# A fourth bank of decays, twice as many weighings on VectorE, and a LayerNorm one batch earlier in a decoder kernel

### Which function is being tuned?

```python
dt = softplus(ts @ W_dt.T + b_dt)          # 8 x 128 x 1024
A = -exp(A_log)                            # 1024 x 16
def step(state, inp):                      # over the 128 positions
    dt_t, B_t, C_t, u_t = inp
    dA = exp(dt_t[..., None] * A)          # the decays
    state = state * dA + (dt_t * u_t)[..., None] * B_t[:, None, :]
    y = einsum('bdn,bn->bd', state, C_t)   # states weighed by C
    return state, y
y = (ys + x * D) * silu(gate)
x = layernorm(x + y @ W_out.T)             # "stage 0" LayerNorm, one per batch
...
corr = ifft(fft(q) * conj(fft(k))).real    # autocorrelation, per head channel
w, idx = top_k(corr, 9); w = softmax(w)
x = layernorm(x + sum_i w_i * v[min(idx_i + pos, L - 1)])   # "stage 1"
```

### What does the change do?

The decays use a fourth PSUM bank (bank 5) up to scan 167, that is round 83, and three from then on. The first column of every batch in bank 5 is zeroed ahead of the loop, and the first output projection waits for scan 167. The weighing of c = 1 is on VectorE in rounds 2, 6, 10, ... and no longer in rounds 3, 11, 19, ...; there it is one multiplication of 512 columns with a broadcast C and no longer two of 256. The stage 0 LayerNorm's first half of batch 7 moves from the head of loop turn 5 to the end of turn 4.

```diff
+WIDE = 2 * (OUT_AT - 2)
...
-        dA = psum[:, 0:3 * HT].rearrange("p (s t) -> p s t", s=3)
...
+        def decay_slot(i):
+            return (0, 1, 2, 5)[i % 4] if i < WIDE else i % 3
+        def decay_free(i):
+            return max([0] + [j + 1 for j in range(i) if decay_slot(j) == decay_slot(i)])
 
         def by_dve(k, c):
-            return c == 1 and k % 8 == 3
+            return c == 1 and k % 4 == 2
 
         def weighed(k, c):
             if by_dve(k, c):
-                return S.h_dve, k // 8 + 1
-            return S.h_act, 2 * k - (k + 4) // 8 + c + 1
+                return S.h_dve, k // 4 + 1
+            return S.h_act, 2 * k - (k + 1) // 4 + c + 1
...
                         pe.wait_ge(S.y_done, MD)
+                        pe.wait_ge(S.scan_done, WIDE)
...
+            act.wait_ge(S.dt_base, 2 * MD)
+            av(bank[5][:, :].rearrange("p (s t) -> p s t", t=L)[:, :, 0:1], zeros[:, 0:HB].unsqueeze(2), ACT.Identity)
...
-                if i >= 3:
-                    act.wait_ge(S.scan_done, i - 2)
+                if decay_free(i):
+                    act.wait_ge(S.scan_done, decay_free(i))
-                av(dA[:, i % 3, :].rearrange("p (b t) -> p b t", b=HB)[:, :, 1:],
+                av(bank[decay_slot(i)][:, :].rearrange("p (b t) -> p b t", b=HB)[:, :, 1:],
...
-                for b in range(2, HB):
-                    last = v.tensor_scalar(hTs[:, k % 2, b, :, :], hT[:, 1, b % 2, :, :],
-                                           ssmC[:, k // (MP * NS), b, k % NS:k % NS + 1], None, ALU.mult)
-                last.then_inc(S.h_dve, 1)
+                cn = ssmC[:, k // (MP * NS), 2:HB, k % NS:k % NS + 1].to_broadcast([P, 2, 2 * P])
+                v.tensor_tensor(hTs[:, k % 2, 2:HB, :, :].rearrange("p b e d -> p b (e d)"),
+                                hT[:, 1, :, :, :].rearrange("p b e d -> p b (e d)"), cn, ALU.mult).then_inc(S.h_dve, 1)
...
-                v.tensor_tensor_scan(hst[:, i % 4, :], dA[:, i % 3, :], bu[:, (k // NG * 2 + e) % 4, k % NG, :], 0.0,
+                v.tensor_tensor_scan(hst[:, i % 4, :], bank[decay_slot(i)][:, :], bu[:, (k // NG * 2 + e) % 4, k % NG, :], 0.0,
...
                 if b == 5:
                     ln_b(1, 3)
-                    out_ln(7)
                     x_ln(4)
...
                 if b + 1 < B:
                     topk(b + 1)
+                if b == 4:
+                    out_ln(7)
```

### What did one profiled run look like?

The page is one execution under the profiler, slowest core; times in us unless marked ns, Lnnn a source line. Parts: engine busy times, 40 slices in busy tenths (PEclk is TensorE's granted clock), DMA queues, the critical chain, the costliest instruction groups (busy, mean ns, idle before and its releaser), DMA issues.

```text
span 1426.8 us, 18327 instructions
## 1 busy us (share of the span) xinstructions
PE 1298.7 (91%) x6432; PEld 934.1 (65%) x6432; DVE 923.0 (65%) x1690; ACT 741.7 (52%) x1438; POOL 646.1 (45%) x471
## 2 busy tenths in 40 slices
PE   7996888788889889989999997999999899999996
PEld 5875666566667654444655553788888787877874
DVE  4775888888889877885534434644444465555566
ACT  5589998999989831121222222544444444444341
POOL 4139988888878702215511102633333344333221
PEclk9997999999999999998999996999999999999998
DMA  5002200030000060012000000322221122121110
GB/s 173 8 25 88 90 1 1 31 148 1 1 1 1 1 180 15 15 52 96 8 23 16 0 15 22 111 75 67 67 74 65 54 74 75 66 68 60 52 52 30
DMA packets 29642, 71.46 MB, mean 50 GB/s; under 512 B 3408, under 2 KB 3664, under 8 KB 27632
## 3 DMA queue, kind: packets, MB, share of 16 engines
q1 hardware_dynamic: 29552, 70.30, 14.8%
HBM read 68.12 MB, written 2.16 MB: 49 GB/s over the span
## 4 chain that ended last, share of the span: by engine, by line
PE 66%; ACT 14%; DVE 11%; issue 5%; POOL 1%; DMA 1%; SPq 1%; DVEq 0%; POOLq 0%; ACTq 0%
PE psum L485 9%; PE psum L487 9%; PE psum L486 9%; ACT arena L942 8%; ACT psum L942 5%; PE psum L890 4%; PE psum L560 4%; PE psum L760 4%; PE psum L917 4%; PE psum L754 3%; PE psum L585 3%; DVE arena L1639 3%; PE psum L574 3%; PE psum L654 2%; PE psum L909 2%
## 5 line engine op out<-in xcount | busy, mean ns | idle before, releaser
L1639 DVE TENSOR_TENSOR_SCAN arena<-psum,arena 128x512 f32<-128x512 f32 x256 | 298.5, 1209 | 59.2 <-ACT psum L942 59.2
L1370 POOL TENSOR_TENSOR arena<-arena 128x1024 f32<-128x1024 f32 x128 | 300.4, 2368 | 51.1 <-DVE arena L1639 50.3
L1306 POOL TENSOR_TENSOR w_split<-arena,w_split 128x512 fp32r<-128x512 f32 x128 | 168.0, 1331 | 310.7 <-ACT w_split L942 310.7
L560 PE MATMUL psum<-prm,arena 128*128 128x128 f32 x1024 | 168.0, 292 | 70.7 <-DVE arena L1639 38.7
L942 ACT ACTIVATE arena<-psum,ssmC 128x256 f32<-128x256 f32 x480 | 193.6, 516 | 38.5 <-PE psum L560 38.5
L560 PEld LDWEIGHTS psum<-prm,arena 128*128 128x128 f32 x1024 | 116.7, 146 | 138.2 <-DVE arena L1639 66.8
L942 ACT ACTIVATE arena<-psum 128x512 f32<-128x512 f32 (+2 forms) x164 | 92.2, 574 | 172.6 <-PE psum L760 53.7
L942 ACT ACTIVATE arena<-arena 128x512 f32<-128x512 f32 (+2 forms) x86 | 64.1, 749 | 224.6 <-DVE arena L1905 223.7
L942 ACT ACTIVATE psum<-arena,amat 128x508 f32<-128x508 f32 x256 | 173.9, 748 | 0.7 <-DVE arena L1639 0.5
L942 ACT ACTIVATE arena<-psum,prm 128x512 f32<-128x512 f32 (+1 forms) x130 | 90.4, 707 | 140.1 <-PE psum L487 75.6
L574 PE MATMUL psum<-prm,arena 128*128 128x128 f32 x1024 | 139.0, 280 | 0.1
(11 more groups left out here) (225 smaller groups left out, 2416.3 us busy)
## 6 DMA issues: line engine op xcount, KB each, us to landing
arena<-wq SPq DMA_DIRECT2D x64, 256.0 KB, 2.5
arena<-wo SPq DMA_DIRECT2D x64, 256.0 KB, 2.8
arena<-bc_scratch SPq DMA_DIRECT2D x8, 1024.0 KB, 4.6
arena<-win SPq DMA_DIRECT2D x16, 256.0 KB, 4.0
arena<-xT SPq DMA_DIRECT2D x8, 256.0 KB, 6.2
x_tok<-xtok SPq DMA_DIRECT2D x1, 2048.0 KB, 10.6
arena<-wout SPq DMA_DIRECT2D x8, 256.0 KB, 5.7
arena<-ctxtok SPq DMA_DIRECT2D x1, 2048.0 KB, 7.9
```

The source lines that it names most:

```text
L560: last = nc.tensor.transpose(hT[:, c, b % 2, e, :], hst[:, (2 * k + e) % 4, b * L:(b + 1) * L], ident)
L1306: gp.tensor_tensor(out_, whole, hi.bitcast(F32), ALU.subtract).then_inc(done, 1)
L1370: gp.tensor_tensor(bu[:, i % 4, :, :], dtu[:, (2 * j + e) % 4, :].unsqueeze(1).to_broadcast([P, NG, HT]), Brep[:, q * NG:(q + 1) * NG, :], ...
L1639: v.tensor_tensor_scan(hst[:, i % 4, :], dA[:, i % 3, :], bu[:, (k // NG * 2 + e) % 4, k % NG, :], 0.0, ALU.mult, ALU.add).then_inc(S.scan ...
```

### How long did it take before?

| what | before |
|---|---|
| median of 3 runs | 1429.25 us (1425.19 to 1431.75) |
| the profiled execution, its time and its span | 1428.63 us, 1426.8 us |
| busy over the span: TensorE, VectorE, ScalarE, GpSimd | 1298.7, 923.0, 741.7, 646.1 us |
| recurrence, first to last scan | 134.3 to 507.5 us |
| busy from 300 to 400 us: TensorE, VectorE, ScalarE, GpSimd | 84.19, 86.68, 92.11, 87.15 us |
| ScalarE idle from 134 to 511 us, waiting for turned states / for a scan to free a decay bank | 38.5 / 0.5 us |
| VectorE's four instructions of the stage 0 LayerNorm of batch 7 (614.52 to 616.25) | 1.73 us |

### Faster or slower?

New time over old: 0.9952, so close to no change.

The changed kernel takes 1422.61 us (median of 11 runs, 1418.47 to 1426.7), the kernel before 1429.25 (1425.19 to 1432.09): a ratio of 0.9952, 95% interval 0.9935 to 0.9969, so 6.9 us less, with 4.4 to 9.3 as the interval. The profiled execution took 1422.61 us and has a span of 1420.8.

A forecast was written before the change was run, and what follows sets the result against it. In the recurrence ScalarE and VectorE bound each other. Added weighings plus 2.5 us, hidden skip scaling minus 4 and the moved LayerNorm minus 1.7 give about -3 us, from 1429.25 to 1426, range 1416 to 1432.

The forecast's parts named there:

- Added weighings cost and don't save: Recurrence: sixteen pairs of rounds with VectorE weighing become 32, each some 0.31 us dearer than two plain rounds; plus 2.5 us.
- The single instruction: VectorE's weighing in the recurrence: one instruction reading 512 PSUM columns replaces two, about 0.62 us instead of 0.77.
- The skip scaling hidden: Recurrence rounds where ScalarE also scales skip matrices: its relief hides 0.58 us of VectorE's gap, seven times; minus 4 us.
- the way to a larger gain: Recurrence rounds with output projection: ScalarE's relief also absorbs their late turns, up to 1416 us; no chance of its own.
- The fourth bank: Recurrence decays: buys nearly nothing, since they hardly wait for a scan to free their bank; no size given.
- The LayerNorm: Attention loop: 1.73 us of VectorE ahead of TensorE's 3.16 us wait moves into a 2.40 us gap; minus 1.7 us.

### Why was the prediction right, and in which terms too small?

The forecast was 1426 us, 3 less than before, range 1416 to 1432, most likely within 0.5%. The kernel took 1422.61, a ratio of 0.9952 (0.9935 to 0.9969): the way was right and the size half of what it became. It lies just within the 0.5% called most likely, and its interval reaches to both sides of that.

**The main cause of the measured gain.** Two things about equal in size: the weighing that VectorE takes over now falls into the round in which ScalarE has extra work and TensorE is often late, and one LayerNorm fills idle time of VectorE ahead of a TensorE wait. With the LayerNorm put back the kernel still took 5.4 us less than before (interval 3.3 to 7.4); with the LayerNorm moved alone, 5.3 less (3.4 to 7.0). The two exceed the 6.9 of both together, but the intervals are wide. By the traces' stretches the recurrence gives 4.1 us (mean of two traces with the old recurrence, 372.2 us, against three with the new, 368.1) and the LayerNorm 3.4. A "block" is 16 rounds of the recurrence, counted from 0; ScalarE has its extra work, the scaling of two matrices for the skip, in round 2. The place's role is shown from both sides: with VectorE's weighing in rounds 2, 10, ... instead of 3, 11, ..., with number and instructions as before, a block takes 44.82 us against 45.36 to 46.11; with the new number and instruction one round later, in rounds 3, 7, ..., the kernel took 1.0004 of the time before (0.9986 to 1.0022).

**Added weighings cost and don't save: right.** The forecast had each pair of rounds with a weighing on VectorE 0.31 us dearer than two plain ones instead of 0.46; measured 0.30 to 0.31 and 0.48 to 0.49, so that the sixteen more come to 1.8 us over eight blocks (the table below) where the forecast had 2.5. With only half as many at the new place, in rounds 2, 10, ..., the kernel took 1417.81 us, 0.9915 of before, and a block 44.42 us instead of 44.96. The reason is the one given: VectorE's two scans and a fixed gap fill a round, 2.34 + 0.33 us; its extra 0.59 us delays the scans, TensorE's transposes and so ScalarE, whose waits for them rose from 38.5 to 45.2 us.

**The single instruction: right.** One multiplication of 512 columns holds VectorE 0.59 us where two of 256 held it 0.77 (forecast: 0.62). The Trainium skill, "Vector Engine (DVE) Microarchitecture Reference", section 5.2, has a fixed cost of about 75 ns for each instruction after queue overlap; here one instruction, of another operation, in place of two saved 0.18 us, more than that alone, and the measurement decides.

**The skip scaling hidden: right, but only part of what the place gives.** The forecast took 0.58 us in seven blocks, 4 us. In quiet blocks, those in which TensorE's granted clock stays at 1.00, the account closes to 0.02 us ("before" is the old recurrence, whose one quiet block is in the trace of the kernel before with only the LayerNorm moved):

| 16 rounds, us | before | changed |
|---|---|---|
| 16 plain rounds of 2.67 | 42.72 | 42.72 |
| y products | 1.08 | 1.02 |
| skip scaling | 0.58 | 0 |
| pairs with a weighing on VectorE | 2 x 0.49 = 0.98 | 4 x 0.30 = 1.20 |
| sum | 45.36 | 44.94 |
| measured, quietest block | 45.36 | 44.96 |

**The term that was mis-sized: late turned states in the early rounds of a block.** The forecast's sum for the recurrence, plus 2.5 and minus 4 us, left out that most blocks of before aren't quiet: in seven of eight TensorE's granted clock drops to 0.50 for a stretch, and these take 45.63 to 46.11 us where the quiet one takes 45.36. All four of the changed kernel take 44.96 or 44.97. Four blocks together took 183.67 and 183.44 us with the old recurrence and 179.85 in the changed kernel, 3.7 less; quiet blocks account for 1.6 of it, the drops for 2.1.

Four of the seven drops come in round 5 and cost 0.72 to 0.75 us each. In the kernel before with the LayerNorm moved, which has the old recurrence, it looks like this (TensorE, ScalarE, VectorE from the weighing on VectorE on):

```profile
242.26 0.41 PE L560 MATMUL psum<-prm,arena 128*128 128x128 f32 x2 [0.80 <-ACT arena L942]
...
243.96 1.12 PE L560 MATMUL psum<-prm,arena 128*128 128x128 f32 x4 [0.69 <-DVE arena L1639]
244.87 1.92 PE L574 MATMUL psum<-prm,arena 128*128 128x128 f32 x8
246.57 1.44 PE L560 MATMUL psum<-prm,arena 128*128 128x128 f32 x8
247.85 1.04 PE L574 MATMUL psum<-prm,arena 128*128 128x128 f32 x8
```

```profile
244.69 1.57 ACT L942 ACTIVATE arena<-psum,ssmC 128x256 f32<-128x256 f32 x4 [1.39 <-PE psum L560]
...
247.83 1.57 ACT L942 ACTIVATE arena<-psum,ssmC 128x256 f32<-128x256 f32 x4 [0.39 <-PE psum L560]
```

```profile
242.69 3.44 DVE L1639 TENSOR_TENSOR_SCAN arena<-psum,arena 128x512 f32<-128x512 f32 x3
246.87 2.34 DVE L1639 TENSOR_TENSOR_SCAN arena<-psum,arena 128x512 f32<-128x512 f32 x2 [0.73 <-ACT psum L942]
250.01 2.34 DVE L1639 TENSOR_TENSOR_SCAN arena<-psum,arena 128x512 f32<-128x512 f32 x2 [0.81 <-ACT psum L942]
```

After idle gaps of 0.80 and 0.69 us TensorE's granted clock is 0.50 (244 to 247 us), its eight summing transposes take 1.92 us instead of 1.04, the turned states come late, ScalarE waits 1.39 us instead of 1.14 and then 0.39 more, and VectorE's gap is 0.73 and 0.81 us instead of 0.48 and 0.33: 0.72 us for this block (46.08 against 45.36). The gap of 0.80 us is ScalarE's skip scaling as TensorE sees it. It is gone where VectorE weighs in round 2, and none of twenty such blocks in five traces has a drop in round 5.

The other three of the seven drops come in round 2, behind the gap in which VectorE makes the y products, and cost 0.27 to 0.53 us. In the kernel before VectorE then waits 1.38 us instead of 0.92 for the round of the weighing:

```profile
237.51 1.22 DVE L1639 TENSOR_TENSOR_SCAN arena<-psum,arena 128x512 f32<-128x512 f32 x1 [1.38 <-ACT psum L942]
```

The changed kernel meets this kind once in its four blocks, from 322.8 us (TensorE, ScalarE, VectorE):

```profile
321.93 0.66 PE L568 MATMUL psum<-prm,arena 128*128 128x128 f32 x4 [1.15 <-DVE arena L1649]
322.43 1.52 PE L582 MATMUL psum<-prm,arena 128*128 128x128 f32 x8
323.74 1.91 PE L568 MATMUL psum<-prm,arena 128*128 128x128 f32 x8
```

```profile
325.26 0.84 ACT L951 ACTIVATE arena<-psum,ssmC 128x256 f32<-128x256 f32 x2
325.99 0.69 ACT L951 ACTIVATE row<-prm 128x128 f32<-128x128 f32 x2
326.58 1.29 ACT L951 ACTIVATE psum<-arena,amat 128x508 f32<-128x508 f32 x2
328.06 1.57 ACT L951 ACTIVATE arena<-psum,ssmC 128x256 f32<-128x256 f32 x4 [0.19 <-PE psum L568]
```

```profile
324.59 1.22 DVE L1649 TENSOR_TENSOR_SCAN arena<-psum,arena 128x512 f32<-128x512 f32 x1 [0.48 <-ACT psum L951]
...
330.24 2.34 DVE L1649 TENSOR_TENSOR_SCAN arena<-psum,arena 128x512 f32<-128x512 f32 x2 [0.48 <-ACT psum L951]
```

The transposes are as slow, but ScalarE weighs only half in this round and catches up; the pair is 5.65 us as everywhere, and the block 44.97. With three banks such a drop cost 0.15 us, and with half as many weighings on VectorE 0.34, so it isn't always absorbed in full. Drops are rarer as well, three in twenty blocks with the weighing in round 2 against seven in eight. Why they don't come is in part argued: the gap of 0.80 us is gone, but drops in round 2 became rarer too, behind a gap that is hardly shorter (1.15 to 1.22 us instead of 1.22). That the relief absorbs such lateness was in the forecast as the way to a larger gain, for the rounds with the output projection. There it isn't shown. From round 84 to the start of round 127 traces with two drops took 131.8 us with the old recurrence and 130.4 and 130.9 with the new, traces without a drop 129.3 and 128.6. That is 0.7 to 1.4 us less, and the terms of the quiet blocks alone give about 1.2 (an estimate: two skip scalings of 0.58, 0.06 at each of two y products and six pairs of 0.49 saved, against ten pairs of 0.30).

**The fourth bank: right.** With three banks throughout, rounds 0 to 83 take the same 236.4 us, and the decays wait the same 0.5 us for scans, all of it behind round 84.

**The LayerNorm: mechanism right, size half.** The forecast had 1.7 us, since 1.73 us of VectorE moved into a gap of 2.40 ahead of which TensorE waited 3.16. That is what the stretch from the products of loop turn 4 to those of turn 5 shows, 16.59 to 14.85 us with the move alone. The missed part is the next turn, 16.12 to 14.43: the 3.16 us of waiting were followed by TensorE at its lower level (granted clock 0.56 over the next stretch with the LayerNorm put back) and the next twelve matmuls took 7.1 us instead of 5.4. With a wait of 1.43 us the clock stays at 1.00, in all six traces that have it; it fell in both that have 3.16.

### What carries over to other kernels?

Moving work from one of two engines that wait for each other pays where it falls beside the first one's extra work, and costs where both are just filled: choose the rounds before the number. Here, with the LayerNorm moved, half as many at the right place took 12.2 us less than the kernel before, all of them 6.9. Not run is the next step, VectorE's weighing in round 2 of every 16 alone; at 0.30 us a pair, measured above, it would save another 0.3 us in 16 rounds (an estimate). Price a removed TensorE wait by what its matmuls take after it as well as by its length, and look at more than one period for events that not every block shows.

### What was not expected of the hardware?

The granted clock falls to 0.50 in the recurrence even after gaps of about 1 us, in some blocks and not in others that look alike: after a gap of 1.22 us it stayed at full speed in one block of the kernel with the moved LayerNorm, and after 1.15 us it fell in the changed one. The Trainium skill, "TensorE: Matmul & The Clock Gate", Part 1, says that when a kernel's matmuls change speed varies from run to run with a free-running phase; the blocks here agree. Traces of one recurrence differ by a few us with it: from round 84 to 127 the old one took 131.8 us with two drops and 129.3 without.
